# Carry copies on ScalarE, two layer-norm steps on GpSimd, and new engine orders in an eight-core two-block kernel

## The chip, the cores and the metric

The kernel runs on one Trainium2 chip, as one program on all 8 cores. Each core takes one batch row of the input (1024 tokens of 128 features, float32), and no core talks to another. The time of a run is the device time of the slowest core in microseconds. Lower is better.

## What is computed

Two blocks follow each other. Each is an adaptive layer norm, a selective state-space scan, a residual, a second adaptive layer norm, and a mixture of experts with a residual.

```python
mod = (silu(c) @ wmod).reshape(8, 6, 1, -1)              # six rows of modulation for each batch row
sa, ca, ga, sb, cb, gb = mod rows                         # ga, gb are kept away from zero
h = layernorm(x) * (1 + ca) + sa
x = x + ga * scan_block(h)
h = layernorm(x) * (1 + cb) + sb
x = x + gb * moe(h)

# block 0: conv of 4 taps, 256 channels x 16 states
dA = exp(dt * A); state = dA * state + dt * B * x; y = sum(state * C) + D * x; y = y * silu(z); y @ W_out
# moe 0: softmax router, top 2 of 8 experts (silu between two matmuls), and a gated shared expert
# block 1: conv of 3 taps, 128 channels x 16 states; here C multiplies the sum over the states
# moe 1: softmax router with bias, top 2 of 8 linear experts with bias
```

The layer norm is `(x - mean) / sqrt(var + 1e-5)`.

## The kernel before

**Tiling.** Block 0 is cut in time into 4 chunks of 256 tokens (`E0`), block 1 into 5 chunks (`E1`: 128, 256, 256, 256, 128). The 256 x 16 states of block 0 fill 16 "pairs" of 128x2x256 for each chunk, 64 pairs in all. Block 1 has 8 for each chunk, 40 in all. For each pair ScalarE makes the decay (`exp0`, L983; `exp1`, L997), then VectorE in block 0 makes `u` in PSUM (`product`, L1169) and scans twice along time (`scan0`, L1184, into the ring `h` of `HP` = 4). GpSimd multiplies the states with C (`hc`, L851) and TensorE adds them up (`sums0`). In block 1 GpSimd makes `u1` in SBUF (`u1_`, L872, a ring of `UP` = 3) and VectorE scans into `sums1` (`scan1`, L1205). The `u1` of pair q+3 may start when pair q is scanned. A scan of a later chunk starts from the last column of the chunk before: `carry0_` (L1192) and `carry1_` (L1213) copy 128x4 values for two pairs. A scan also waits until the column of its ring slot has been copied (`s_carry0`, `s_carry1`).

**Layer norms.** There are 17 of them, by position and chunk. VectorE takes `stats_` (L1130) and `aggr` (L1137), then `var_eps_` adds EPS to the variance (L1143) and negates the mean (L1144). GpSimd raises to the power -0.5 (`rstd_`, L820) and makes the shift (`shift_`, L825). ScalarE normalises (`norm`, L912), TensorE transposes (`xnT`, L1449), ScalarE applies the modulation (`hT`, L927).

**Routing.** `route` is a chain of 18 (block 0) or 17 (block 1) small VectorE operations for each chunk, each waiting for the one before. Operation 5 (block 0) or 6 (block 1) waits for ScalarE's exponential (`ex_`). `split` adds four in block 0. Later come `mix1` (L1312), eight steps for each chunk of block 1 which each wait for the one before.

**Order.** Every engine works through a list written out ahead (`tasks`, `PLANNED`, `plan`). Tasks are sorted by the numbers in `PLANNED`, and each engine then runs strictly in that order, waiting on semaphores. The same holds for SyncE, which issues all DMAs: `dt` and `dtx` of a chunk are stored to DRAM and loaded back repeated over partitions. `BANKS` deals four PSUM banks to the matmul groups. `KEEP_WARM` says how many dummy matmuls of the identity TensorE issues when it claims a bank (`keep_warm`, L1388, 84 in all, each two instructions). Another 12 of them, `warm_up` (L1402), open the program. ScalarE needs one table set for exp and ln and another for silu, so each change between them costs a table load (L890, L1027 and others).

Of the kernel before, what the change touches and what calls it, by code (L numbers as in the profile page):

```python
# [18 lines left out]
ALU = mybir.AluOpType  # L19
# [20 lines left out]
EPS = 1e-5  # L40
# [19 lines left out]
HP = 4  # L60
# [32 lines left out]
def tasks():  # L93
# [18 lines left out]
    for pos in range(4):  # L112
        for c in range(N1 if pos == 3 else N0):
            for engine, names in (("dve", "stats aggr var_eps"), ("pool", "rstd shift"), ("act", "norm hT"), ("pe", "xnT")):
                for name in names.split():
                    order[engine].append((name, (pos, c)))
# [11 lines left out]
    each("dve", "carry0", (N0 - 1) * PC0 // 2)  # L128
# [15 lines left out]
    each("dve", "carry1", (N1 - 1) * PH // 2)  # L144
# [6 lines left out]
    for f in range(2):  # L151
        for c in range(N1 if f else N0):
# [10 lines left out]
        "load": (0, 4, 9, 14, 18, 22, 27, 32, 42, 47),  # L163
        "rows0": (157, 291, 501, 715),
        "c0": (175, 327, 531, 793),
        "dt_store0": (219, 248, 349, 381, 566, 585, 787, 824),
        "dtx_store0": (236, 255, 368, 387, 579, 598, 805, 818),
        "dt_load0": (242, 279, 375, 416, 592, 616, 812, 854),
        "dtx_load0": (261, 285, 393, 410, 604, 622, 830, 840),
        "rows1": (1157, 1504, 1669, 1888, 1926),  # L170
        "b1": (1177, 1525, 1686, 1906, 1954),
        "d_store1": (1144, 1512, 1634, 1871, 1941),
        "d_load1": (1171, 1541, 1662, 1900, 1968),
        "store": (1987, 2174, 2286, 2349, 2385),
# [3 lines left out]
        "constants_rest": (71,),  # L178
        "w_conv0": (43,),
        "diag_d": (125,),  # L180
        "fold_out0": (155,),
        "fold_moe0": (161,),
        "w_conv1": (142,),
        "fold_blk1": (187,),
        "rstd": (33, 111, 117, 132, 604, 886, 1184, 1478, 993, 1295, 1498, 1727, 1547, 1845, 1924, 2137, 2191),
        "shift": (41, 124, 131, 140, 612, 893, 1192, 1485, 1012, 1303, 1511, 1745, 1553, 1852, 1931, 2145,
            2197),
        "dtx0": (222, 355, 566, 792),
        "hc": (317, 329, 343, 367, 379, 392, 404, 416, 428, 441, 453, 465, 479, 492, 505, 518, 533, 545, 578,
            590, 613, 627, 641, 653, 669, 682, 701, 714, 731, 748, 760, 779, 804, 816, 843, 857, 895, 914, 941,  # L190
            953, 975, 999, 1014, 1026, 1044, 1059, 1073, 1086, 1105, 1122, 1148, 1172, 1200, 1225, 1238, 1265,
            1283, 1309, 1322, 1342, 1359, 1371, 1392, 1405),
        "dtx1": (1139, 1504, 1626, 1863, 1935),
        "u1": (1212, 1219, 1250, 1417, 1424, 1431, 1438, 1456, 1589, 1601, 1613, 1632, 1645, 1657, 1715, 1733,
            1747, 1759, 1771, 1784, 1796, 1808, 1820, 1833, 1948, 1960, 1972, 1984, 1997, 2009, 2021, 2033,
            2046, 2052, 2059, 2066, 2073, 2090, 2097, 2104),
    },
    "act": {
        "silu_c": (42,),
        "neg_a": (65,),  # L200
        "low_rank": (172,),
        "norm": (44, 137, 144, 155, 617, 896, 1198, 1492, 1023, 1313, 1514, 1749, 1555, 1859, 1934, 2148, 2200),
        "hT": (67, 163, 167, 267, 649, 938, 1217, 1506, 1042, 1336, 1542, 1775, 1573, 1903, 1972, 2164, 2216),
        "xs0": (132, 258, 474, 690),
        "zs0": (263, 272, 579, 879),
        "xdbl0": (152, 281, 496, 710),
        "abs0": (177, 313, 523, 741),
        "softexp0": (197, 321, 531, 749),
        "softln0": (204, 331, 541, 758),
        "combT0": (855, 1157, 1364, 1589),  # L210
        "exp0": (297, 301, 305, 309, 317, 327, 336, 340, 344, 348, 352, 356, 360, 364, 368, 372, 376, 380, 384,
            388, 392, 396, 400, 404, 408, 412, 416, 420, 427, 431, 435, 439, 453, 457, 492, 499, 503, 507, 511,
            515, 519, 527, 537, 546, 550, 554, 558, 562, 597, 601, 605, 609, 613, 625, 629, 633, 641, 645, 653,
            657, 669, 673, 713, 717, 721, 725, 729, 733, 737, 745, 754, 764, 768, 772, 779, 783, 823, 827, 831,
            835, 843, 847, 858, 862, 934, 942, 946, 950, 954, 958, 962, 966, 975, 979, 1019, 1030, 1034, 1038,
            1047, 1051, 1055, 1059, 1063, 1067, 1110, 1116, 1123, 1127, 1131, 1135, 1139, 1143, 1149, 1153,
            1172, 1176, 1234, 1240, 1244, 1248, 1252, 1256, 1266, 1270, 1309, 1321, 1325, 1329),
        "silu_h": (800, 805, 883, 904, 918, 1001, 1087, 1193, 1206, 1214, 1287, 1292, 1385, 1406, 1449, 1537,
            1547, 1649, 1654, 1672),
        "xz1": (1084, 1379, 1569, 1816, 1880),  # L220
        "abs1": (1096, 1476, 1587, 1838, 1900),
        "softexp1": (1114, 1482, 1605, 1844, 1920),
        "softln1": (1120, 1488, 1612, 1851, 1926),
        "xdbl1": (1147, 1500, 1659, 1883, 1922),
# [1534 lines left out]
```

## Time and profile before

| what | value |
|---|---|
| median of 3 runs | 354.64 us (351.77 to 358.4) |
| time of the profiled execution | 351.0 us |
| its span, slowest core (core 5) | 349.2 us |
| spans of the 8 cores | 341.2 to 349.2 us |
| VectorE busy | 290.8 us (83%) |
| TensorE matmuls busy | 257.8 us (74%) |
| ScalarE busy | 192.2 us (55%) |
| GpSimd busy | 169.1 us (48%) |
| mean granted TensorE clock, core 5 | 0.784 |

A busy share says how much of the span an engine was executing. The span runs from the first to the last instruction of a core. The difference of 1.8 us between time and span lies outside the profile of the engines. Instructions of one engine overlap a little, so their durations add up to more than their busy time.

### The profile page before, as it was taken

To read this page: it belongs to the slowest core of one execution; us is meant where nothing else is said; L and a number is where in the kernel's file an instruction comes from. 1 tells how busy PE (TensorE), PEld (TensorE's weight loads), DVE (VectorE), ACT (ScalarE), POOL (GpSimd) and SP (SyncE) were. 2 spreads that over 40 slices of the span, in tenths; PEclk is the share of its full clock that TensorE was granted. 3 is DMA by queue.
4 is the path that set the end of the run, shared out by engine and by line. 5 is a ranking of instruction groups with operands and counts; after the bars stand their busy time and mean duration, and the time that the engine had idled before them with its cause. 6 is when DMAs were issued, how large, how long until landed. Compare 5 with 4: busy or idle time off the path is not lost. (4 is left out here: it accounts for less than half of the span.)

```text
span 349.2 us, 4747 instructions; the slowest of 8 cores (341.2 to 349.2 us)
## 1 busy us (share of the span) xinstructions
PE 257.8 (74%) x1366; PEld 171.3 (49%) x1366; DVE 290.8 (83%) x722; ACT 192.2 (55%) x393; POOL 169.1 (48%) x197
## 2 busy tenths in 40 slices
PE   6699996769789677956786598869165691865984
PEld 6476684336455447633674465748043461322532
DVE  1330069999999999999999999778999669997796
ACT  4226396477666757578487358784456472431300
POOL 2866127555764553465474464255754236552100
PEclk9565889756895579986799889988759698556799
DMA  6942554401630192000210000614100062000000
GB/s 145 281 105 66 179 180 159 150 4 60 200 103 4 23 267 74 3 0 0 78 33 0 0 2 1 186 44 140 59 1 0 32 198 98 0 2 0 17 16 23
DMA packets 12748, 25.58 MB, mean 73 GB/s; under 512 B 1673, under 2 KB 7473, under 8 KB 12594
## 3 DMA queue, kind: packets, MB, share of 16 engines
q1 hardware_dynamic: 12722, 25.28, 24.7%
q8 instruction: 11, 0.18, 0.2%
q14 instruction: 15, 0.12, 0.1%
HBM read 21.41 MB, written 3.87 MB: 72 GB/s over the span
## 5 line engine op out<-in xcount | busy, mean ns | idle before, releaser
L851 POOL TENSOR_TENSOR sums<-h,c_rep 128x512 f32<-128x512 f32 x64 | 80.9, 1270 | 72.6 <-DVE h L1184 66.4
L983 ACT ACTIVATE da<-dt_rep,pack_mix 128x256 f32<-128x256 f32 x128 | 57.1, 499 | 37.4 <-DVE h L1184 37.3
L1184 DVE TENSOR_TENSOR_SCAN h<-da,carry,u 128x256 f32<-128x256 f32 x96 | 67.3, 727 | 0.0
L1205 DVE TENSOR_TENSOR_SCAN sums<-da,carry,u 128x256 f32<-128x256 f32 (+1 forms) x64 | 52.0, 857 | 2.0 <-issue 1.9
L1169 DVE TENSOR_TENSOR u<-dtx_rep,b_rep 128x512 f32<-128x512 f32 x64 | 43.0, 676 | 8.6 <-DMA dtx_rep<-dtx 8.6
L1388 PE MATMUL mm<-ident 128*128 128x128 f32 x168 | 31.8, 335 | 18.5 <-DVE ddx L1157 5.2
L1388 PEld LDWEIGHTS mm<-ident 128*128 128x128 f32 x168 | 26.8, 235 | 26.9 <-DVE ddx L1157 6.0
L872 POOL TENSOR_TENSOR u<-rep 128x256 f32<-128x256 f32 (+1 forms) x24 | 23.4, 975 | 18.9 <-DVE sums L1205 18.9
L872 POOL TENSOR_TENSOR u<-dtx_rep,dt_rep 128x512 f32<-128x512 f32 x16 | 22.2, 1397 | 17.9 <-DVE sums L1205 12.0
L820 POOL TENSOR_TENSOR rstd<-var_eps,neg_half 128x2 f32<-128x2 f32 (+1 forms) x17 | 12.4, 730 | 35.1 <-DVE neg_mean L1144 35.1
L1529 PE MATMUL mm<-sums,state_sum 128*32 128x256 f32 x256 | 22.0, 473 | 9.3 <-POOL sums L851 9.2
L997 ACT ACTIVATE da<-rep,pack_mix 128x128 f32<-128x128 f32 (+1 forms) x48 | 18.5, 428 | 16.7 <-DVE sums L1205 16.6
L1542 PE MATMUL mm<-sums,state_sum 128*32 128x256 f32 (+1 forms) x160 | 14.1, 470 | 16.2 <-DVE sums L1205 16.2
L1462 PE MATMUL mm<-hA,w_conv 128*128 128x256 f32 x64 | 22.9, 519 | 3.9 <-POOL w_conv L774 3.9
L1583 PE MATMUL mm<-hB,pack_moe 128*128 128x256 f32 x80 | 23.5, 425 | 0.5 <-ACT sg L1010 0.5
L1607 PE MATMUL mm<-pack_moe,hw 128*128 128x128 f32 x144 | 21.7, 298 | 2.3 <-DVE hw L1256 2.3
L890 ACT ACT_TABLE_LOAD x18 | 23.1, 1283 | 0.3
L1607 PEld LDWEIGHTS mm<-pack_moe,hw 128*128 128x128 f32 x144 | 20.0, 211 | 5.3 <-DVE hw L1256 3.7
L1679 PE MATMUL mm<-pack_blk,hB 128*128 128x512 f32 x32 | 21.3, 794 | 0.0
L1184 DVE TENSOR_TENSOR_SCAN h<-da,u 128x256 f32<-128x256 f32 x32 | 19.4, 661 | 2.1 <-ACT da L983 2.1
L1312 DVE SCALAR_TENSOR_TENSOR x<-mm,comb,x 128x128 f32<-128x128 f32 x64 | 20.1, 345 | 1.2 <-PE mm L1679 0.7
L912 ACT ACTIVATE xn<-x,shift,rstd 128x128 f32<-128x128 f32 x32 | 14.0, 485 | 12.1 <-POOL shift L825 11.9
(179 smaller groups left out, 503.7 us busy)
## 6 DMA issues: line engine op xcount, KB each, us to landing
dt_rep<-dt SPq DMA_DIRECT2D x8, 512.0 KB, 5.4
dtx_rep<-dtx SPq DMA_DIRECT2D x8, 512.0 KB, 5.8
c_rep<-rows SPq DMA_DIRECT2D x4, 512.0 KB, 4.4
dt_rep<-d SPq DMA_DIRECT2D x4, 512.0 KB, 6.3
pack_moe<-in_moe SPq DMA_DIRECT2D x1, 1216.0 KB, 8.7
dt<-dt SPq DMA_DIRECT2D x8, 128.0 KB, 2.1
dtx<-dtx SPq DMA_DIRECT2D x8, 128.0 KB, 4.3
rep<-d SPq DMA_DIRECT2D x4, 256.0 KB, 3.8
```

Source lines behind the costliest of these rows:

```text
L851: pool.tensor_tensor(sums0[:, p % SP0, :, 0:n], h[:, p % HP, :, 0:n], v, ALU.mult).then_inc(s_hc, 1)
L872: pool.tensor_tensor(u1[:, q % UP, :, 0:n], b_rows, dtx_k.unsqueeze(1).to_broadcast([P, 2, n]), ALU.mult).then_inc(s_u1, 1)
L890: act.preload_act_table_set("natural_log_exp_and_others")
L983: ins = act.activation(da0[:, p % DP0, i, 0:n], dt_rep[:, c % 2, n * k:n * k + n], ACT.Exp, scale=a0[:, k, s:s + 1])
L1169: dve.tensor_tensor(u[:, p % UB, :, 0:n], dtx_rep[:, c % 2, n * k:n * k + n].unsqueeze(1).to_broadcast([P, 2, n]), b_rep[:, ip, :, 0:n], A ...
L1184: ins = dve.tensor_tensor_scan(h[:, p % HP, i, 0:n], da0[:, p % DP0, i, 0:n], u[:, p % UB, i, 0:n], carry0[:, ring, i:i + 1] if c else 0.0 ...
L1205: ins = dve.tensor_tensor_scan(sums1[:, q % SP1, i, 0:n], da1[:, q % DP1, i, 0:n], u1[:, q % UP, i, 0:n], carry1[:, ring, i:i + 1] if c el ...
L1388: pe.matmul(mm[:, b, 0:P], ident[:], ident[:], start=True, stop=True)
L1462: pe.matmul(v[:, CW * m:CW * m + n], w_conv0[:, k, P * m:P * m + P], hA[:, o:o + n], start=(k == 0), stop=False)
L1529: ins = pe.matmul(v[R * k:R * k + R, CW * m:CW * m + n], state_sum[:], sums0[:, (KPH * b + k) % SP0, i, 0:n], start=False, stop=(ip == IP ...
L1583: ins = pe.matmul(v[:, CW * k:CW * k + n], w1[:, 2 * j + k, :], hB[:, A0[c]:A0[c] + n], start=True, stop=True)
L1607: ins = pe.matmul(acc[:, D * i:D * i + D], src[:, P * i:P * i + P], w2[:, e, :], start=(e == 0 and i == 0), stop=(e == NE), skip_group_che ...
```

## The change

1. `carry0_` and `carry1_` (24 and 16 copies of 128x4) go from VectorE to ScalarE. What they wait for, and who waits for them, stays.
2. `var_eps_` (two instructions for each of 17 norms) goes from VectorE to GpSimd, ahead of `rstd_`.
3. `KEEP_WARM` is empty, so the 84 dummy matmuls at bank claims are gone. `warm_up` stays.
4. `PLANNED` and `BANKS` are new: every engine has another order. No other task is added or taken away.

Some of what the new order does, read from the lists. On VectorE each `route` chain of block 0 chunk 0 is in two runs, that of chunk 2 has one scan inside it, and all others stand unbroken. In block 0 `product` p+1 mostly stands right behind the second scan of pair p-1. On GpSimd `constants_rest` now comes before the first norm. On SyncE the four stores of a chunk stand ahead of its four loads, and the late loads are ordered moe0, blk1, low, mods, x_rest. On ScalarE silu and exp tasks alternate more often.

```diff
-            for engine, names in (("dve", "stats aggr var_eps"), ("pool", "rstd shift"), ("act", "norm hT"), ("pe", "xnT")):
+            for engine, names in (("dve", "stats aggr"), ("pool", "var_eps rstd shift"), ("act", "norm hT"), ("pe", "xnT")):
...
-    each("dve", "carry0", (N0 - 1) * PC0 // 2)
+    each("act", "carry0", (N0 - 1) * PC0 // 2)
...
-    each("dve", "carry1", (N1 - 1) * PH // 2)
+    each("act", "carry1", (N1 - 1) * PH // 2)
...
     "sp": {
-        "load": (0, 4, 9, 14, 18, 22, 27, 32, 42, 47),
+        "load": (1, 0, 2, 4, 3, 9, 8, 7, 5, 6),
...
     "pool": {
         "constants": (0,),
-        "constants_rest": (71,),
-        "w_conv0": (43,),
...
+        "constants_rest": (1,),
+        "w_conv0": (5,),
...
+        "var_eps": (2, 9, 13, 14, 41, 68, 94, 111, 66, 90, 113, 130, 128, 144, 150, 166, 169),
...
     "act": {
...
+        "carry0": (30, 36, 41, 46, 56, 63, 68, 73, 84, 92, 98, 104, 111, 115, 123, 129, 136, 142, 148,
+            153, 159, 171, 177, 189),
...
+        "carry1": (236, 243, 250, 261, 271, 277, 285, 288, 301, 314, 322, 323, 338, 343, 348, 356),
...
-KEEP_WARM = (0, 0, 0, 0, 0, 0, 1, 0, 0, 0, 0, 0, 0, 0, 0, 1, 15, 0, 0, 0, 0, 2, 6, 0, 0, 0, 0, 0, 0, 0, 2, 1, 0,
...
+KEEP_WARM = ()
...
+            def var_eps_(pos, c):
+                v = tiles_of(*((A1, E1) if pos == 3 else (A0, E0)), c)
+                pool.wait_ge(s_aggr[pos], c + 1)
+                pool.tensor_scalar(var_eps[:, pos, v], mean_var[:, pos, v, 1], EPS, None, ALU.add).then_inc(s_vareps[pos], 1)
+                pool.tensor_scalar(neg_mean[:, pos, v], mean_var[:, pos, v, 0], -1.0, None, ALU.mult
+                                  ).then_inc(s_vareps[pos], 1)
...
+            def carry0_(j):
+                p, n = 2 * j, E0[2 * j // PC0]
+                act.wait_ge(s_scan0, p + 2)
+                act.copy(carry0[:, p % PC0:p % PC0 + 2, :], h[:, p % HP:p % HP + 2, :, n - 1]).then_inc(s_carry0, 1)
...
+            def carry1_(j):
+                q, n = 2 * j, E1[2 * j // PH]
+                act.wait_ge(s_scan1, q + 2)
+                act.copy(carry1[:, q % PH:q % PH + 2, :], sums1[:, q % SP1:q % SP1 + 2, :, n - 1]
+                                ).then_inc(s_carry1, 1)
```

The same three functions are taken out of the VectorE block, where they stood with `dve.tensor_copy` and `dve.tensor_scalar`.

## Rows read from the trace of the kernel before

**Rows 1.** The page: span, and busy time of the engines.

```profile
span 349.2 us, 4747 instructions; the slowest of 8 cores (341.2 to 349.2 us)
PE 257.8 (74%) x1366; PEld 171.3 (49%) x1366; DVE 290.8 (83%) x722; ACT 192.2 (55%) x393; POOL 169.1 (48%) x197
```

**Rows 2.** Busy time by stretch; the number after POOL is the granted clock.

```profile
17.50:35.00 17.50, 17.50 (x58) 11.62 (x58) 3.28 (x6) 7.54 (x15) 12.01 (x20) 0.60 0.33 85
```

**Rows 3.** VectorE by line and form: busy us, mean ns, idle before.

```profile
L1205 DVE TENSOR_TENSOR_SCAN sums<-da,carry,u 128x256 f32<-128x256 f32 x48 | 43.8, 953 | 0.1
L1192 DVE COPY carry<-h 128x4 f32<-128x4 f32 x24 | 13.5, 563 | 0.0
L1143 DVE TENSOR_SCALAR var_eps<-mean_var 128x2 f32<-128x2 f32 x15 | 5.0, 339 | 0.0
L1361 DVE TENSOR_TENSOR pick<-pick,ex 128x16 f32<-128x16 f32 x7 | 4.6, 651 | 0.1
L1213 DVE COPY carry<-sums 128x4 f32<-128x4 f32 x16 | 3.2, 208 | 0.1
L1144 DVE TENSOR_SCALAR neg_mean<-mean_var 128x2 f32<-128x2 f32 x15 | 2.4, 163 | 0.0
```

**Rows 4.** Chain that ended last, in order of time: start, us, what.

```profile
331.61 0.61 DVE x L1312 x2
...
340.84 1.16 PE mm L1388 x8
...
344.10 0.36 DVE x L1312
344.46 0.02 issue
344.48 0.36 DVE x L1312
```

**Rows 5.** Timeline of block 0 from 100 us: start, us, engine, line.

```profile
101.76 2.62 POOL L851 TENSOR_TENSOR sums<-h,c_rep 128x512 f32<-128x512 f32 x2 [1.99 <-DVE h L1184]
...
103.63 0.78 DVE L1192 COPY carry<-h 128x4 f32<-128x4 f32 x1
```

**Rows 6.** Timeline of block 1 from 286 us.

```profile
286.68 4.19 POOL L872 TENSOR_TENSOR u<-dtx_rep,dt_rep 128x512 f32<-128x512 f32 x3 [1.13 <-DMA dtx_rep<-rows]
...
288.19 3.22 DVE L1205 TENSOR_TENSOR_SCAN sums<-da,carry,u 128x256 f32<-128x256 f32 x2
```

**Rows 7.** Timeline of the first 50 us.

```profile
11.68 0.10 POOL L737 MEMSET soft_eps<- 128x1 f32 x1
...
11.80 3.78 PE L1462 MATMUL mm<-hA,w_conv 128*128 128x256 f32 x8 [3.94 <-POOL w_conv L774]
...
17.34 0.91 POOL L765 TENSOR_SCALAR_AFFINE_SELECT pick_row<-pick_row 96x32 bf16<-96x32 bf16 x3
...
25.13 1.92 PE L1485 MATMUL mm<-xs,pack_mix 128*33 128x256 f32 x4
...
35.07 0.69 DVE L1151 SCALAR_TENSOR_TENSOR dt<-mm,dt 128x512 f32<-128x512 f32 x1 [9.36 <-ACT dt L970]
...
38.17 2.00 PE L1462 MATMUL mm<-hA,w_conv 128*128 128x256 f32 x8
...
47.70 2.42 DVE L1184 TENSOR_TENSOR_SCAN h<-da,u 128x256 f32<-128x256 f32 x4 [2.08 <-ACT da L983]
```

**Rows 8.** Waits of VectorE: us in total, times, longest.

```profile
DVE lgs L1340 <- PE mm L1564: 4.5, 3, 2.9
DVE y L1284 <- PE mm L1542: 3.6, 2, 3.4
DVE mm L1290 <- PE mm L1657: 2.4, 2, 2.0
```

**Rows 9.** ScalarE by line and form: busy us, mean ns, idle before.

```profile
L890 ACT ACT_TABLE_LOAD x18 | 23.1, 1283 | 0.3
L1042 ACT COPY xdbl<-mm 16x128 f32<-16x128 f32 x2 | 0.5, 238 | 0.0
```

## What the time should be, and why

> **What bounds the kernel now.** I read the page first: VectorE is busy for 290.8 of 349.2 us, and no other engine comes near it [rows 1]. The view by stretch comes second, and then the timeline: before the first scan at 47.70 us VectorE mostly waits, and from there to the end it is nearly full [rows 7]. Of the 301.5 us after 47.70 it idles for 18.5, most of it in block 1 and in the last 30 us, behind TensorE's sums, expert matmuls and logits [rows 8]. So the kernel is a head of 47.7 us, in which a chain through DMA, GpSimd, ScalarE and TensorE decides, and then the sum of VectorE's steps plus its waits. I work the change out in these terms: head, steps of VectorE, its waits for GpSimd inside instructions, its idle time.
>
> **What leaves VectorE.** Instructions of VectorE overlap: two `mix1` steps in a row take 0.61 us where one takes 0.35, so the next starts 0.26 us after the first, some 0.08 us before it ends [rows 4]. I charge each removed instruction its duration less 0.08. The copies of block 0: 13.5 - 24 x 0.08 = 11.6 us. Those of block 1: 3.2 - 16 x 0.08 = 1.9. The two steps of the norms: 5.0 + 2.4 for fifteen of them and 0.6 for the two narrow ones, 8.0 - 34 x 0.08 = 5.3 [rows 3]. About 2 us of these last fall in the head, where they are not on the path. That leaves -16.8 us after the first scan.
>
> Why does a copy of 128x4 take 563 ns on average in block 0 and 208 in block 1 [rows 3]? The timeline shows one of 0.78 us that starts at 103.63 and ends at 104.41, just after GpSimd's two `hc` end at 104.38 [rows 5]. The cheap ones take 0.15. So the copy waits until GpSimd's instruction is over, and this wait goes with it, as the instruction behind it is a `product` or a scan that reads PSUM, and those take the same time beside GpSimd or not.
>
> **What the new order adds.** Where an instruction needs the result of the one directly ahead of it, the overlap is lost. The last `mix1` steps show it: 0.36 us, 0.02 of issue, the next at 344.48, so 0.38 from start to start instead of 0.26, or 0.12 more [rows 4]. I counted such neighbours in both VectorE lists, from the waits in the code. Before there are 57: 37 in `route`, 9 in `mix1`, 4 in `split`, 7 others. After there are 277: 146 in `route`, 50 `product` steps right behind the scan that frees their buffer, 28 in `mix1`, 16 in `split`, 15 in `aggr`, 22 others. That is 220 more, some 5 of them in the head: 215 x 0.12 = +25.8 us. The lower bound is +18, if a third of them stand where VectorE would have waited anyway; the upper is +26.4. I take the whole price, since VectorE is full where most of them stand. This alone outweighs what the moved steps give.
>
> **Waits for GpSimd inside VectorE's instructions.** `route` pays too: the `pick` times `ex` step takes 651 ns on average where 0.16 is its floor [rows 3]. Over all `route` steps 21 are held, for 18 us together: 6.9 in block 0's first three chunks and 11.1 in block 1. Spread between scans, they meet a fresh `hc` each time. The new order runs them in five batches there, and a batch can meet only the `hc` of the last scan, at most 1.3 us, on average about 0.6 as three start with steps that read PSUM. So 3 us instead of 6.9, -4 (bounds -6.9 and 0). In block 1 scans themselves are held: their mean is 953 ns, against 0.72 for those that stand free, and two scans took 3.22 us while three `u1` of GpSimd took 4.19 [rows 3, 6]. GpSimd starts a `u1` whenever a pair is scanned, so what counts is what VectorE does next. I counted how often something that reads PSUM or the norm statistics covers it: of 37 releases 35 are bare before and 28 after. Scans, routes and small steps of block 1 lose about 28 us to the 35, so 0.8 each, and -5.6 us in all (bounds -12 if the uncovered ones get shorter too, +4 if batches of `route` meet a second `u1`).
>
> The Trainium skill says on its page SBUF — State Buffer, under Who interferes with whom, that VectorE and GpSimd hold a shared port pair for a whole instruction, and that ScalarE has ports of its own. The trace agrees with the first by the 0.78 us copy. By the second the copies on ScalarE would wait for nobody; no row here shows it.
>
> **The head.** The GpSimd list now runs `constants_rest` first, which took from 11.68 to 18.25 us [rows 7]. Begun at 1.8 it ends near 8.4, so the first norm is some 4 us later. `w_conv0` ends near 12.6 instead of 11.7, and TensorE has `zs0` (1.9 us at the low clock) before `xs0`, which starts near 13.9 instead of 11.80. Against that, `xdbl0` now follows `xs0` at once, where it had stood behind gate_rows, mods_b, low_rank and dummies until 25.13 (-3.3), and `dt0` comes out near 34.3 instead of 35.07. SyncE then issues four stores and c0 before the loads, so the first `dtx` load is some 1 us later after `dt0`; but ScalarE no longer has `zs0`, a table load and `xdbl0` in between, which had held the first scan back 2.08 us [rows 7]. Net -1 us, bounds -4 and +2.
>
> **Waits on others.** `cy2` waited 3.4 us for the sums [rows 8]; four `mix1` steps (2.2 us) now stand ahead of it: -2.2. The first logits of block 1 came 2.9 us late [rows 8]; from `aggr` to the logits that chain took 5.8 us, and the new order covers 3.9 of it: -1. `gate1` of chunk 1 now stands directly behind `cy1`, and such a pair cost 2.0 us in chunk 2 [rows 8]: +2. In block 0 the first residual has one scan and one product as cover for the output matmuls: +0.8. On the last chain three pieces of dummies stood, 2.4 us, the largest 1.16 [rows 4]: -2.4. GpSimd's two extra steps ahead of each `rstd` are not in the trace. The nearest are its shift (0.2 us) below and VectorE's 0.34 and 0.16 above, so 0.4 a norm, hidden by scans except at about two norms of block 1: +0.8.
>
> ScalarE pays most. Its nearest copy, 16x128, takes 238 ns [rows 9]; 40 x 0.24 = 9.5 us at most, and I take 0.2 each, 8 us. Counting changes between silu and exp in its two lists gives 36 table loads before and 50 after: 14 x 1.283 = 18 us more [rows 9]. It is busy 192 of 349 us and mostly waits for scans, so 26 us fit; its decay rings are 6 and 3 pairs deep, and at the copies the new list has 1 to 7 decays of block 0 ahead of the scan. If that cover fails all 26 are on the path. I take +1. What a held copy would hold: the decays behind it on ScalarE, and through `s_carry0` the scan two pairs on, 3.8 us later.
>
> The Trainium skill, page ScalarE: Activation LUTs, under What ACT_TABLE_LOAD costs, counts 2.66 us for a switch, drain included, which would make 37 us instead of 18. The trace shows silu work starting right behind loads of 1.28 us, so the measurement decides.
>
> **The sum.** -16.8 + 25.8 - 4 - 5.6 - 1 - 2.2 - 1 + 2 + 0.8 - 2.4 + 0.8 + 1 = -2.6 us. The profiled execution took 351.0 us with a span of 349.2, which gives a span of 346.6. Its time is 1% below the median of the runs, 354.64, so the prediction against that median is 354.64 - 2.6 = 352.0 us.
>
> **Rivals.** A measurement of this kernel can tell about 2%, or 7 us, from no change.
> First, clearly faster. The batches free VectorE of more port waits than I charge, the bound of -12 instead of -5.6, and a quarter of the neighbours fall into old waits (-6). That gives 352 - 12 = 340, and the edge of 2%, 347.5, is passed with less than half of it. For it: 18.5 us of idle time are there to be filled. Against it: the 0.12 is seen at every neighbour of the trace. Chance 0.28, centred at 343.
> Second, slower through ScalarE. In block 0's expert phase each `silu_h` now stands between decays, and costs two loads. By the rows (0.5 us a decay, 1.28 a load, 0.6 a silu) a chain from one scan to its `silu_h` takes 2.8 us against 2.7 to 4 of cover on VectorE. If every one of chunks 0 and 1 comes late by a load, 10 us are added, and it decides from 9.7 on. Half of the 26 us gives 365. For it: no slack in the counts. Against: ScalarE is idle for 157 us of the span [rows 1]. Chance 0.18.
> Third, slower through TensorE. Eight conv matmuls take 3.78 us where the granted clock was 0.60, the mix of the levels 1.2 and 2.4 GHz, and 2.00 later [rows 2, 7]. Without dummies more of them run at 1.2 GHz. My estimate is +1 for each of the five chunks of block 1, where `cy` and `gate1` wait 3.4 and 2.0 us for matmuls [rows 8], and twice that at the end, +5 more: 362. Chance 0.12. The Trainium skill's page TensorE: Matmul & The Clock Gate, Part 1, states that an idle engine falls to 1.2 GHz, which speaks for this one.
>
> My forecast, within 2%, keeps 0.42, its own range 346 to 359. Faster by over 2%: 0.29. Within: 0.43. Slower: 0.28. From 341 to 366 us about 2 in 10 are left out.
>
> **What would show it.** Dependent `route` steps 0.21 us apart in unbroken runs. VectorE's busy time near 290, no lower, though 74 instructions are gone. No copy above 0.3 us on ScalarE, and 50 table loads. The first scan between 44 and 50 us. The granted clock below 0.78. I am wrong if scans of block 0 wait for decays or for carries, or if VectorE's idle time after the first scan leaves 15 to 25 us.

## The result, and the profile after

| what | before | after |
|---|---|---|
| median of 4 runs each, same chip | 354.25 us (351.77 to 358.4) | 361.95 us (361.83 to 362.75) |
| ratio | 1 | 1.0252, 95% interval 1.0177 to 1.0328 |
| span of the slowest core | 349.2 us | 360.0 us |
| mean granted clock, by core | 0.773 to 0.796 | 0.718 to 0.726 |

Medians are over all executions of a kernel (one of b_nodummies below took 467.97 us, with conv matmuls of 0.82 us instead of 0.52, and its trace is the one that was kept, so no stages are given there), ratios over those that were not slowed on one half of the chip.

The change makes the kernel 2.5% slower, outside the forecast of 346 to 359 us. The page of the kernel after, its span and busy times, answers to [rows 1]:

```profile
span 360.0 us, 4450 instructions; the slowest of 8 cores (357.3 to 360.0 us)
PE 253.9 (71%) x1198; PEld 158.0 (44%) x1198; DVE 279.3 (78%) x648; ACT 216.1 (60%) x447; POOL 177.6 (49%) x231
```

VectorE does 74 instructions less and is busy for 11.5 us less, yet the span is 10.8 us longer. So 22 us more of it go by with VectorE doing nothing. The waits of VectorE by reason (us in all, how many, the largest) answer to [rows 8]:

```profile
DVE dt L1153 <- ACT dt L968: 17.3, 2, 15.1
DVE mm L1281 <- PE mm L1648: 6.0, 4, 2.2
DVE h L1186 <- ACT da L981: 5.7, 2, 4.3
DVE y L1275 <- PE mm L1533: 3.7, 5, 1.4
DVE mx L1335 <- PE mm L1555: 3.5, 3, 2.2
DVE lgs L1331 <- PE mm L1555: 2.9, 5, 0.9
DVE hw L1247 <- issue: 2.6, 4, 0.8
```

The one long wait of `cy` for the sums (3.4 us) is gone as forecast, but five short ones of the same total stand in its place (3.7 us against 3.6). The waits for ScalarE's `dt` and `da` are new outside the head: a `dt0` of 2.2 us and a scan `h` of 4.3 (the 1.4 beside it is the first scan's). Around them stand many waits of 0.5 to 0.9 us, such as the four at `hw0`.

Where they begin is seen in VectorE's timeline after, from 29 to 64 us (start, us, what, in brackets the idle time before it), which answers to [rows 7]:

```profile
29.32 0.69 DVE L1153 SCALAR_TENSOR_TENSOR dt<-mm,dt 128x512 f32<-128x512 f32 x1 [15.05 <-ACT dt L968]
...
33.89 0.16 DVE L1103 COPY mods<-mm 128x6 f32<-128x6 f32 x1 [3.87 <-PE mm L1411]
34.16 0.48 DVE L1139 BATCH_NORM_STATS2 stats<-x 128x6 f32<-128x128 f32 x2
...
45.73 1.26 DVE L1186 TENSOR_TENSOR_SCAN h<-da,u 128x256 f32<-128x256 f32 x2 [1.45 <-ACT da L981]
...
52.00 1.27 DVE L1186 TENSOR_TENSOR_SCAN h<-da,u 128x256 f32<-128x256 f32 x2 [4.27 <-ACT da L981]
...
63.13 0.69 DVE L1153 SCALAR_TENSOR_TENSOR dt<-mm,dt 128x512 f32<-128x512 f32 x1 [2.21 <-ACT dt L968]
```

`dt0` of chunk 0 is 5.8 us earlier than before (29.32 against 35.07), but the first scan only 2.0 (45.73 against 47.70). The second pair then waits 4.27 us for its decay. ScalarE's timeline says why:

```profile
43.95 0.88 ACT L910 ACTIVATE xn<-x,shift,rstd 128x128 f32<-128x128 f32 x2 [5.04 <-POOL shift L823]
44.74 0.89 ACT L981 ACTIVATE da<-dt_rep,pack_mix 128x256 f32<-128x256 f32 x2
45.64 1.28 ACT L936 ACT_TABLE_LOAD   x1
...
48.36 0.60 ACT L936 ACTIVATE xs<-mm 128x512 f32<-128x512 f32 x1 [1.43 <-PE mm L1455]
...
49.43 1.28 ACT L888 ACT_TABLE_LOAD   x1
50.73 0.51 ACT L981 ACTIVATE da<-dt_rep,pack_mix 128x256 f32<-128x256 f32 x1
...
55.39 0.18 ACT L1076 COPY carry<-h 128x4 f32<-128x4 f32 x1
```

Between the decays of pair 0 (44.74) and pair 1 (50.73) stand two table loads, a wait for TensorE, the silu of chunk 1 and the modulation of chunk 2. And ScalarE came to the decays of pair 0 only at 44.74, since the norm of chunk 2 (43.95) stands ahead of them and had to wait for GpSimd:

```profile
8.39 0.23 POOL L809 TENSOR_SCALAR var_eps<-mean_var 128x2 f32<-128x2 f32 x1
8.70 0.23 POOL L810 TENSOR_SCALAR neg_mean<-mean_var 128x2 f32<-128x2 f32 x1
9.01 0.72 POOL L818 TENSOR_TENSOR rstd<-var_eps,neg_half 128x2 f32<-128x2 f32 x1
...
40.36 2.61 POOL L791 TENSOR_TENSOR pack_moe<-pack_moe,gates 128x1152 f32<-128x1152 f32 x1
42.94 0.71 POOL L818 TENSOR_TENSOR rstd<-var_eps,neg_half 128x2 f32<-128x2 f32 x1
```

The moved norm steps take 0.23 us on GpSimd, start to start 0.30, so 0.6 us a norm where the prediction took 0.4. What is late is the place of the norms in the lists. The `stats` of chunk 1 stand behind `mods_b` on VectorE (34.16 above), and its norm came at 36.63; the `rstd` of chunk 2 stands behind the expert weights' gating on GpSimd.

The wait for TensorE in the middle is for the convolution of chunk 1, and it differs between the cores. The second eight matmuls of it on core 1 and on core 3, and the scans of pair 1 on core 3:

```profile
43.89 3.78 PE L1453 MATMUL mm<-hA,w_conv 128*128 128x256 f32 x8
```

```profile
43.43 2.00 PE L1453 MATMUL mm<-hA,w_conv 128*128 128x256 f32 x8
...
50.59 1.26 DVE L1186 TENSOR_TENSOR_SCAN h<-da,u 128x256 f32<-128x256 f32 x2 [2.86 <-ACT da L981]
```

On cores 3, 4 and 7 the granted clock from 35 to 47.7 us was 0.69 to 0.73; there ScalarE does not wait for these matmuls, and pair 1 waits 2.9 us. On the other five cores it was 0.50 to 0.52, so nearly all of the stretch ran at the lower level of 1.2 GHz; there ScalarE waits 1.2 to 1.5 us for them, and pair 1 waits 4.1 to 4.3. (The kernel before had 0.77 to 0.90 in this stretch.) So some 1.4 of the 4.27 us go with TensorE's clock.

To see where the 10.8 us lie, I cut VectorE's trace after the first scan three ways: durations of its instructions, gaps under 60 ns between them (negative where they overlap), and gaps over 60 ns, called idle below.

| slowest core, after minus before | us |
|---|---|
| up to the first scan | -2.0 |
| durations | -31.4 |
| gaps under 60 ns (-45.0 to -16.1) | +28.9 |
| idle (16.5 to 31.9) | +15.4 |
| sum | +10.9 |

The second cut is by stage, for VectorE, as the median of the 8 cores: the head up to the first scan; stage A from the first to the last scan of block 0 (the wait just before the first scan belongs to the head, though the prediction's 18.5 us of idle time and the 2.9 us in the expectation of b_product count it); stage B on to the last scan of block 1; and the tail C.

| kernel | head | A | B | C | span | idle A | small gaps A | idle B |
|---|---|---|---|---|---|---|---|---|
| before | 47.0 | 158.5 | 116.1 | 26.5 | 347.9 | 1.0 | -26.8 | 13.4 |
| after | 45.7 | 170.7 | 116.1 | 26.5 | 359.7 | 12.0 | -9.8 | 16.6 |

The whole loss is in block 0's scan phase: +12.2 us, which is +17.0 of small gaps and +11.0 of idle, less 15.7 of durations. Stage B is as long as before, with 3.2 us more idle time. VectorE's waits over 150 ns in stage A behind the first pairs are these, beside 0.5 us for ScalarE's silu; in the kernel before all of stage A has one such wait, of 0.5 us:

```profile
DVE hw L1247 <- issue: 1.9, 3, 0.7
DVE x L1218 <- PE mm L1544: 1.6, 2, 0.8
DVE mx L1335 <- PE mm L1555: 1.3, 2, 0.9
```

The `hw` wait at 134.78 us ends just behind TensorE's `cb` matmuls (134.05 to 134.69), so it too is a wait for TensorE. The experiments below are read in the same columns.

### The profile page after: what moved, and what is told of

The parts are those of the page before. It is cut to its first block, busy times and chain, and to the rows that moved or that the text cites. A ratio compares the mean times of both kernels' runs of the same rounds, so it can differ in the third digit from the quotient of the medians.

```text
span 360.0 us, 4450 instructions; the slowest of 8 cores (357.3 to 360.0 us)
## 1 busy us (share of the span) xinstructions
PE 253.9 (71%) x1198; PEld 158.0 (44%) x1198; DVE 279.3 (78%) x648; ACT 216.1 (60%) x447; POOL 177.6 (49%) x231
## 4 chain that ended last, share of the span: by engine, by line
DVE 31%; PE 30%; ACT 20%; issue 11%; POOL 7%; DVEq 1%; POOLq 0%; ACTq 0%
DVE h L1186 9%; DVE sums L1202 8%; ACT da L981 5%; PE mm L1670 4%; PE mm L1453 3%; ACT L888 3%; DVE x L1303 3%; POOL sums L849 3%; PE mm L1520 2%; ACT da L995 2%; PE mm L1533 2%; PE mm L1598 2%; PE mm L1555 2%; ACT L1025 1%; PE b_rep L1500 1%
## 5 line engine op out<-in xcount | busy, mean ns | idle before, releaser
L981 ACT ACTIVATE da<-dt_rep,pack_mix 128x256 f32<-128x256 f32 x128 | 55.5, 498 | 8.5 <-DVE h L1186 8.3
L870 POOL TENSOR_TENSOR u<-dtx_rep,dt_rep 128x512 f32<-128x512 f32 x16 | 23.5, 1474 | 16.0 <-DVE sums L1202 14.8
L1520 PE MATMUL mm<-sums,state_sum 128*32 128x256 f32 x256 | 24.3, 514 | 9.5 <-POOL sums L849 9.5
L1670 PE MATMUL mm<-pack_blk,hB 128*128 128x512 f32 x32 | 29.1, 1037 | 1.6 <-DVE x L1303 0.7
L1574 PE MATMUL mm<-hB,pack_moe 128*128 128x256 f32 x80 | 27.3, 482 | 2.4 <-ACT h_act L1025 1.3
L910 ACT ACTIVATE xn<-x,shift,rstd 128x128 f32<-128x128 f32 x32 | 14.1, 485 | 24.3 <-POOL shift L823 24.0
L1598 PE MATMUL mm<-pack_moe,hw 128*128 128x128 f32 x144 | 24.6, 327 | 5.8 <-DVE hw L1247 5.8
L1598 PEld LDWEIGHTS mm<-pack_moe,hw 128*128 128x128 f32 x144 | 21.6, 231 | 11.5 <-DVE hw L1247 9.4
L1440 PE MATMUL mm<-ident,xn 128*128 128x128 f32 x32 | 9.6, 397 | 20.2 <-ACT xn L910 19.5
L1574 PEld LDWEIGHTS mm<-hB,pack_moe 128*128 128x128 f32 x80 | 17.5, 238 | 8.4 <-ACT h_act L1025 2.5
L1453 PEld LDWEIGHTS mm<-hA,w_conv 128*128 128x128 f32 x64 | 15.9, 259 | 8.2 <-issue 2.3
```

The lines of the kernel that those rows point to most:

```text
L870: pool.tensor_tensor(u1[:, q % UP, :, 0:n], b_rows, dtx_k.unsqueeze(1).to_broadcast([P, 2, n]), ALU.mult).then_inc(s_u1, 1)
L981: ins = act.activation(da0[:, p % DP0, i, 0:n], dt_rep[:, c % 2, n * k:n * k + n], ACT.Exp, scale=a0[:, k, s:s + 1])
L1453: pe.matmul(v[:, CW * m:CW * m + n], w_conv0[:, k, P * m:P * m + P], hA[:, o:o + n], start=(k == 0), stop=False)
L1520: ins = pe.matmul(v[R * k:R * k + R, CW * m:CW * m + n], state_sum[:], sums0[:, (KPH * b + k) % SP0, i, 0:n], start=False, stop=(ip == IP ...
L1574: ins = pe.matmul(v[:, CW * k:CW * k + n], w1[:, 2 * j + k, :], hB[:, A0[c]:A0[c] + n], start=True, stop=True)
L1598: ins = pe.matmul(acc[:, D * i:D * i + D], src[:, P * i:P * i + P], w2[:, e, :], start=(e == 0 and i == 0), stop=(e == NE), skip_group_che ...
```

## The experiments

Two theories. **N**: the new order costs what its dependent neighbours cost, and the moves themselves are good. **W**: neighbours fall into waits that are there anyway, and what costs is how the new order lets VectorE wait, in the head above all. The rivals of the prediction, ScalarE's load (**S**) and the missing dummies with the lower clock (**C**), are tested beside them. H stands in the expectations for the waits in and right behind the head, R and L for what b_batch weighs. "Ratio" is against the kernel before on the same chip, with its 95% interval.

### The parts of the change, in the old order

**b_nodummies**: before without the 84 dummies.

```diff
-KEEP_WARM = (0, 0, 0, 0, 0, 0, 1, ...
+KEEP_WARM = ()
```

> The kernel before with KEEP_WARM empty and nothing else changed. Theory N (the new order of VectorE with its 220 more dependent neighbours is the cause of the loss): within 2 us of before, as the 2.4 us of dummies on the last chain go and some matmuls come slower. Theory C (the lower granted clock without dummies, 0.72 against 0.78, is the cause): 5 to 8 us slower, with the clock near 0.72 and VectorE waiting longer for sums, output matmuls and logits.

Measured 353.23 us, ratio 1.0026 (0.9982 to 1.007). The granted clock fell from 0.79 to 0.73 (medians over the cores) and the time did not change. In the old order the dummies and the clock that they hold up neither cost nor give anything measurable. C falls there.

**b_both**: before, with the copies on ScalarE and the norm steps on GpSimd, at their old places in time.

```diff
-    each("dve", "carry0", (N0 - 1) * PC0 // 2)
+    each("act", "carry0", (N0 - 1) * PC0 // 2)
-    each("dve", "carry1", (N1 - 1) * PH // 2)
+    each("act", "carry1", (N1 - 1) * PH // 2)
-    for engine, names in (("dve", "stats aggr var_eps"), ("pool", "rstd shift"), ...
+    for engine, names in (("dve", "stats aggr"), ("pool", "var_eps rstd shift"), ...
```

> The kernel before with the carry copies on ScalarE and the two norm steps on GpSimd, old orders and dummies kept (a moved step takes the old due time of VectorE, the norm steps that of their rstd). Theory N: VectorE loses 16.8 us of steps and no neighbour is added, so 10 to 17 us faster, near 340. Theory S (ScalarE can't take the copies, they hold its decays): within 3 us of before or slower, with VectorE waiting for decays or carries.

Measured 348.03 us, ratio 0.9825 (0.9746 to 0.9905). Stages 45.9 / 147.4 / 120.6 / 27.5. So the moves give 11.1 us in stage A, where the copies alone were priced at 11.6, and lose 4.5 in stage B, where idle goes from 13.4 to 19.1. The kernel is some 6 us faster, where N expected 10 to 17. The timeline of b_both shows one such place:

```profile
260.14 0.20 ACT L1090 COPY carry<-sums 128x4 f32<-128x4 f32 x1 [3.17 <-DVE sums L1211]
260.36 1.28 ACT L897 ACT_TABLE_LOAD   x1
261.65 0.51 ACT L1004 ACTIVATE da<-rep,pack_mix 128x256 f32<-128x256 f32 x1
...
262.92 0.75 DVE L1211 TENSOR_TENSOR_SCAN sums<-da,carry,u 128x256 f32<-128x256 f32 x1 [2.67 <-issue]
```

ScalarE stands 3.17 us at the copy, waiting for the scan. Behind it are a table load and the decays that the next scan needs, and the ring of decays in block 1 is only 3 deep. The scan starts 2.67 us late.

**b_carry**: the copies alone, all 40 on ScalarE.

```diff
-    each("dve", "carry0", (N0 - 1) * PC0 // 2)
+    each("act", "carry0", (N0 - 1) * PC0 // 2)
-    each("dve", "carry1", (N1 - 1) * PH // 2)
+    each("act", "carry1", (N1 - 1) * PH // 2)
```

> The kernel before with the carry copies alone on ScalarE, all else as before. Theory N: 13.5 us of VectorE's steps with their waits for GpSimd go, so 8 to 13 us faster. Theory S: no gain. The difference to the run with both moves is what the norm steps give: 2 to 4 us by N, less than nothing if GpSimd's longer chain to rstd decides.

Measured 348.04 us, ratio 0.9804 (0.9711 to 0.9897), idle in stage B 17.6. The same as b_both: nearly all of the gain is the copies', and the idle time of stage B too. The 2 to 4 us expected of the norm steps do not show.

**b_carry0**: only block 0's 24 copies on ScalarE.

```diff
-    each("dve", "carry0", (N0 - 1) * PC0 // 2)
+    each("act", "carry0", (N0 - 1) * PC0 // 2)
```

> The kernel before with only the copies of block 0 on ScalarE; those of block 1 stay on VectorE. Block 0's scan phase should lose 10 us as with both copies moved. If the 3 to 4 us given back in block 1 came from ScalarE's copies there (held decays with a ring of 3), 2 to 4 us faster than the run with all carries moved, near 343. If it came from the matmul chains there, the same as that run, 347.

Measured 342.76 us (342.38 to 343.92), ratio 0.9754 (0.9686 to 0.9823). Stages 46.8 / 149.4 / 116.3 / 25.1, idle in B 13.7 as before. This has the lowest median of all versions. Its interval overlaps that of b_carry; what tells the two apart is stage B, 114.9 to 117.6 us on the eight cores here and 118.7 to 120.3 in b_carry.

### The parts of the new order, put into old orders

**b_batch**: before, with each `route` chain unbroken behind the step that waits for `ex_`, and `split` behind it.

```diff
+    for f, c, first in chains:          # first = 6 (block 0) or 7 (block 1)
+        steps = [t for t in d if t is a route step >= first, or the split, of (f, c)]
+        put steps right behind route(f, c, first - 1)
```

> The kernel before with each route chain unbroken from its wait for the exponential to its end, and the split steps right behind. Theory N: some 100 more neighbours at 0.12 us cost 12 us, and up to 15 us of waits for GpSimd inside route go, so within 5 us of before. Rival R (port waits weigh more than neighbours): 5 to 10 us faster. Rival L (the batch delays the scans behind it and the units that feed on them): 5 us slower or more.

Measured 364.15 us, ratio 1.0293 (1.0218 to 1.0368). Stages 47.6 / 161.0 / 123.9 / 27.6. All `route` steps together fall from 41.6 to 32.6 us, so the batches do free VectorE of GpSimd's port, but stage B alone grows by 7.8, with small gaps, longer scans (63.2 to 65.8 us) and 4.4 us more idle time. That is more than N expected (within 5 us), and what the expectation called L.

**b_product**: before, with every `product` right behind the scan that frees its buffer.

```diff
+    for p in range(2, NP0):
+        d.remove(("product", (p,)))
+        d.insert(d.index(("scan0", (p - 2, 1))) + 1, ("product", (p,)))
```

> The kernel before with every product of block 0 put directly behind the scan that frees its buffer, nothing else moved. This adds some 60 dependent neighbours where VectorE is full (2.9 us idle in 158). Theory N: 60 x 0.115 = +7 us, 2% slower. Theory W (a neighbour's latency disappears in waits on other engines, as the run with the products moved back in the changed kernel suggested): within 2 us.

Measured 367.37 us, ratio 1.0433 (1.0334 to 1.0533). Stage A grows by 14.1 us for 62 products (it is 172.6 to 173.8 on all eight cores): 8.9 of small gaps, 2.3 of idle, 2.9 of longer instructions. 62 x 0.12 would be 7.4, so this is twice what N priced, and W falls in the old order. By form, busy us and mean ns:

```profile
L1173 DVE TENSOR_TENSOR u<-dtx_rep,b_rep 128x512 f32<-128x512 f32 x64 | 44.4, 696 | 11.3 <-DMA dtx_rep<-dtx 8.3
```

**c_product**: the same edit on b_carry0.

> The same version with every product of block 0 directly behind the scan that frees its buffer. The same edit in the kernel before cost 14 us. Theory N at its priced gap: 60 x 0.12 = 7 us slower than the 343 us version, near 350. If copies on VectorE or their waits for GpSimd made up the other half, this shows 7 and not 14; if the surplus is in waits for other engines, 14 again.

Measured 355.55 us, ratio 1.0115 (1.0062 to 1.0168), against 342.76 of b_carry0. Stage A +13.0: small gaps +8.5, durations +5.6, idle -1.1. The products by form, and one neighbour in the timeline of c_product. b_carry0:

```profile
L1174 DVE TENSOR_TENSOR u<-dtx_rep,b_rep 128x512 f32<-128x512 f32 x64 | 42.2, 677 | 8.4 <-DMA dtx_rep<-dtx 8.4
```

c_product:

```profile
L1178 DVE TENSOR_TENSOR u<-dtx_rep,b_rep 128x512 f32<-128x512 f32 x64 | 44.4, 696 | 11.6 <-DMA dtx_rep<-dtx 8.6
```

c_product, timeline:

```profile
99.29 1.39 DVE L1193 TENSOR_TENSOR_SCAN h<-da,carry,u 128x256 f32<-128x256 f32 x2
100.71 0.69 DVE L1178 TENSOR_TENSOR u<-dtx_rep,b_rep 128x512 f32<-128x512 f32 x1
```

The scan ends at 100.68 and the product starts at 100.71, where a free one starts before its forerunner ends. It takes 0.69 instead of 0.68. The price of this edit holds in both old orders, but only some 9 us of it belong to the neighbours themselves: the gaps ahead of the 62 products grow by 8.0 us and the products by 1.2, 0.15 us each. Another 3.7 are small VectorE steps over SBUF (routing, `split`, norms) that are held longer: 21 of them take over 0.25 us in stage A where b_carry0 has 12, and each of the 21 ends 25 to 41 ns after an instruction of GpSimd. The edit moved them in time against GpSimd's `hc`. The same steps grow by 3.3 us in b_product.

**c_loads**: b_carry0 with 14 more table loads of ScalarE in block 0, as many as the change adds.

```diff
+                if i == 0 and p % 4 == 3 and p < 56:
+                    act.preload_act_table_set("natural_log_exp_and_others")
```

> The old order with block 0's copies on ScalarE (the fastest version so far, 343 us), and 14 more table loads of ScalarE's exp set, one at the first decay of every fourth pair of block 0: 18 us more of ScalarE's work and nothing else. Theory S (ScalarE's extra loads reach VectorE): 5 us slower or more than that version. Theory N: within 2 us, as ScalarE has that much room in block 0.

Measured 348.02 us (344.6 to 349.54), ratio 0.9893 (0.9812 to 0.9973). That is some 5 us over b_carry0, on another chip and with a spread of 5 us. 14 loads are 18 us on ScalarE. In the profiled executions stage A is 1.7 us longer (151.1 against 149.4), with 1.5 more of idle (4.6 against 3.1). So between a tenth (stage A) and three tenths (the time) of the added load reaches VectorE, between what the two theories gave. S is neither free nor the 26 us of its bound. These loads are spread evenly over block 0; what loads cost where they stand close together, as in the new order, this does not show.

**c_nodummies**: b_carry0 without dummies.

```diff
-KEEP_WARM = (0, 0, 0, 0, 0, 0, 1, ...
+KEEP_WARM = ()
```

> The same version without the 84 dummies. In the kernel before their removal changed nothing. Theory C (the clock begins to matter once VectorE has less to do): 3 us slower or more. Otherwise within 2 us of 343.

Measured 344.13 us (343.15 to 345.6), against 342.76 with them, and 351.21 of the kernel before beside it. No change beyond what a measurement tells, with the clock down from 0.79 to 0.74. C falls here too.

### The parts of the new order, taken out of the kernel after

**a_product**: after, with the 50 products one place later, so that a scan stands between.

```diff
+    for p: swap product(p) with the scan0(p - 1, 0) behind it, where scan0(p - 2, 1) stands ahead
```

> The changed kernel with each product of block 0 that stands directly behind the scan it waits for moved one place back, behind the first scan of the next pair. 50 dependent neighbours go. Theory N: 50 x 0.115 = 5.8 us faster than the changed kernel, with the product groups overlapping again. If VectorE is held by ScalarE in block 0 anyway (theory S), under 2 us.

Measured 362.32 us, ratio 1.0279 (1.0218 to 1.034). VectorE's busy time falls from 279.3 to 273.1, the small gaps of stage A shrink by 3.8, and its idle time grows from 12.0 to 16.7. Here W holds: in this order what the neighbours cost is the cover of the next wait.

**a_head**: after, with `xs0`, `hT` and `xdbl0` of chunk 1 on ScalarE behind the decays of five pairs.

```diff
+    move("act", xs0(1), hT(0, 2), xdbl0(1), behind exp0(4, 1))
```

> The changed kernel with xs0, hT and xdbl0 of chunk 1 on ScalarE moved behind the decays of the first five pairs. In the changed kernel the second decay pair waited behind them, and VectorE stood for 4.3 us at 47.7 us. Theory H (the head's loss is this wait): 3 to 5 us faster. If the step behind it, dt0 of chunk 1, only waits longer instead (2.2 us already): no change.

Measured 366.93 us, ratio 1.0413 (1.0361 to 1.0464). The waits of VectorE:

```profile
DVE dt L1158 <- ACT dt L973: 22.9, 2, 15.1
```

`dt0` of chunk 1 now waits 7.8 us instead of 2.2. The scans of pair 1 no longer wait, but the wait has only moved, and the kernel is 5 us slower where H expected 3 to 5 faster: ScalarE has too much to do between 44 and 60 us in either order. What must change is when it can begin.

**a_head2**: after, with the norms of chunks 1 to 3 made early on all engines.

```diff
+    move("sp", load x_rest, ahead of load moe0)
+    move("dve", stats, aggr (0, 1..3), ahead of dt0(0))
+    move("pool", var_eps, rstd, shift (0, 1..3), ahead of w_conv1)
+    move("act", norm(0, 1), hT(0, 1), ahead of abs0(0))
+    move("act", xs0(1), ahead of exp0(0, 0))
+    move("pe", xnT(0, 1) ahead of spread_b(0, 0); xs0(1, .) ahead of mods_b)
```

> The changed kernel with the norms of chunks 1 to 3 of the first position made early, as in the kernel before (x_rest loaded ahead of moe0, statistics ahead of dt0, GpSimd's steps ahead of w_conv1, norm and conv of chunk 1 earlier). Theory H (ScalarE's late norm and conv of chunk 1 cost the head 4.3 + 2.2 us of VectorE's time): 5 to 7 us faster than the changed kernel, and no wait over 1 us before the 10th pair. If another chain comes late in its place: under 2 us.

Measured 360.99 us, ratio 1.0256 (1.0168 to 1.0344), so no gain in the time. Still, the median of the core spans falls from 359.7 to 354.5, stage A to 166.3, and its idle time from 12.0 to 7.7. In this execution the time is that of one core:

```profile
core 0: 354.1 us, clock 0.737
...
core 4: 360.3 us, clock 0.709
```

Core 4 in VectorE's timeline:

```profile
30.44 0.69 DVE L1167 SCALAR_TENSOR_TENSOR dt<-mm,dt 128x512 f32<-128x512 f32 x1 [14.16 <-ACT dt L982]
...
44.27 0.17 DVE L1117 COPY mods<-mm 128x6 f32<-128x6 f32 x1 [13.14 <-PE mm L1425]
...
50.58 1.26 DVE L1200 TENSOR_TENSOR_SCAN h<-da,u 128x256 f32<-128x256 f32 x2
...
61.98 0.69 DVE L1167 SCALAR_TENSOR_TENSOR dt<-mm,dt 128x512 f32<-128x512 f32 x1 [0.51 <-ACT dt L982]
```

The second `dt0` waits 0.51 us instead of 2.21, as meant. But the modulation's matmuls came 6 us later than in the kernel after on five cores (39.9 to 40.1 us against 33.9) and 9 to 10 us later on three; on this one they came last, and with them the first scan at 50.58. So the late norms are worth 4 to 5 us on the median core; that they are worth it in the time is not shown.

**a_head2p**: a_head2 with a_product's edit.

> The run before this one (norms early) and the products of block 0 moved one place back too. Theory N: with the head's waits gone, the 50 neighbours' 5.8 us show, so 4 to 6 us faster than with the early norms alone. Theory W: under 2 us.

Measured 357.77 us, ratio 1.0203 (1.0105 to 1.0302). Median span 355.6 against 354.5 of a_head2. Stage A is 1.3 us shorter with 4.0 us more idle time in it (11.7 against 7.7). The time is 3.2 us below a_head2's, between the two theories, but the intervals overlap, and over all executions the median core takes the same (355.0 against 354.9). So again the neighbours of this order mostly pay for cover.

**a_dummies**: after, with the 84 dummies back at the matmul groups that had them.

```diff
-KEEP_WARM = ()
+KEEP_WARM = tuple(old count of the group with this name, for each group)
```

> The changed kernel with the 84 dummies back, each at the bank claim of the same matmul group as in the kernel before. Theory C (the lower clock is the cause): 5 to 8 us faster than the changed kernel, clock back near 0.78. Theory N: within 3 us of it.

Measured 379.21 us, ratio 1.077 (1.0702 to 1.0837), 5% above after, at a granted clock of 0.72 to 0.76, a little higher. Neither theory expected this. VectorE's idle time after the first scan grows from 31.9 to 49.0 us, which is the whole loss. The waits of VectorE:

```profile
DVE mx L1335 <- PE mm L1555: 5.9, 4, 2.9
DVE lgs L1331 <- PE mm L1555: 5.3, 4, 3.0
DVE x L1218 <- PE mm L1662: 4.7, 3, 2.8
```

In the new order VectorE asks for matmul results as soon as they can be there, so TensorE's dummies stand on the path. Leaving them out was right for this order. It gave nothing against the old one. From 35 to 47.7 us the clock on the profiled core is 0.50 with the dummies too, so their absence is not what made it low there.

## Why the prediction was wrong

The prediction, 352.0 us and within 2%, was wrong: the kernel is slower, at 361.95 us. By its own steps, on the slowest core, with the overlap of 0.08 us that the prediction charged for each of the 66 instructions removed after the first scan, 5.3 us, moved from the small gaps to their own row:

| step | forecast | measured |
|---|---|---|
| the head | -1 | -2.0 |
| what leaves VectorE | -16.8 | -22.4 + 5.3 = -17.1 |
| waits inside instructions (ports) | -9.6 | -15.1 |
| longer instructions | 0 | +6.1 |
| 215 dependent neighbours | +25.8 | 28.9 - 5.3 = +23.6 |
| waits on others, with the dummies | -1.0 | +15.4 |
| sum | -2.6 | +10.9 |

**The step that failed is "Waits on others"**, which gave -1.0 us with ScalarE at +1. It measured +15.4. I had priced five waits that I could name in the old trace, and asked of ScalarE only whether its sum fits into 349 us. The trace after has 49 waits where before has 21. The dear ones stand in the 20 us after the first scan, where two table loads, a wait for TensorE and the next chunks' silu and modulation lie between the decays of the first pairs (waits of 4.3 and 2.2 us). In a_head2, which brings the norms forward, idle in A goes from 12.0 to 7.7, so some 4 of the 11 us there come from the late norms. Most of the rest in A are waits of 0.5 to 0.9 us for TensorE, 4.8 us together. It is what an order with little cover leaves: a_product and a_head2p, which make VectorE's work shorter, get longer waits for it. What the 14 table loads cost in this order was not tried apart, and stays open. The prediction's own signs of being wrong both came: scans of block 0 waited for decays, and the idle time of 31.9 us lies outside 15 to 25.

**What leaves VectorE**: right, for VectorE's own time (-17.1), and b_both shows it without the new order: stage A -11.1. What I missed is block 1. There the copies on ScalarE hold decays behind them, as the prediction said of a held copy, but it gave this no price. It costs stage B 4 to 6 us of idle in b_carry and b_both, and nothing in b_carry0. In the kernel after it does not show: of its waits in stage B those for TensorE are 13.2 us, those for decays 0.2.

**The neighbours**: the count was right (gaps of 0 to 60 ns after the first scan: 58 before, 267 after), and the price near: +23.6 against +25.8. From start to start it is 0.115 us, as a dependent product starts 34 ns after the scan's end and a free one 80 ns before it. But the whole effect in old orders is twice as large, 14.1 and 13.0 us for 62 products (0.21 to 0.23 each), in part because small steps are held longer by GpSimd. By a_product, in the new order the same neighbours are worth nothing, since their time is cover. So theory N holds for the direction of the change and in the old orders, W for what could be won back in the new one.

**Port waits**: right in kind, too small in size (-15.1 against -9.6). In part for this reason VectorE's busy time is 279.3 us, where the prediction looked for about 290 and no lower. `route` was held for 18.0 us before and for 2.4 after, -15.6, where I took -4 and part of the -5.6. A batch meets GpSimd almost never. The form that took 651 ns in [rows 3], and the start of two of its steps after:

```profile
L1352 DVE TENSOR_TENSOR pick<-pick,ex 128x16 f32<-128x16 f32 x7 | 1.2, 175 | 0.2
```

```profile
162.04 0.17 DVE L1335 TENSOR_REDUCE mx<-mm 128x2 f32<-128x16 f32 x1 [0.90 <-PE mm L1555]
162.25 0.17 DVE L1336 TENSOR_TENSOR lgs<-mm,mx 128x16 f32<-128x16 f32 x1
162.46 0.18 DVE L1340 SCALAR_TENSOR_TENSOR pick<-lgs,rev 128x16 f32<-128x16 f32 x1
```

They are 0.21 us apart, as forecast. The scans of block 1, which I thought would get free too, did not (986 ns against 953 in [rows 3]):

```profile
L1202 DVE TENSOR_TENSOR_SCAN sums<-da,carry,u 128x256 f32<-128x256 f32 x48 | 44.4, 986 | 0.8 <-issue 0.5 <-ACT da L995 0.2
```

**The rivals.** The second, slower through ScalarE, had the right direction and for part of the loss the right engine, but the wrong place and size: the `silu_h` steps cost VectorE 0.5 us in stage A, the first pairs 6.5. The third, through TensorE's clock, gave 362, the measured number, but by luck: it put its 10 us into block 1 and the tail, and stages B and C are as long as before. The dummies it blamed have no effect in b_nodummies and c_nodummies. Yet the clock has a part in the first pairs, the 1.4 us above. The lower granted clock of the kernel after is real, and no run explains all of it, as a_dummies brings the dummies back and reaches only 0.72 to 0.76. In stage A, where the loss lies, it is nearly the same before and after (the number after POOL's busy time is the granted clock):

```profile
47.70:206.20 158.50, 119.77 (x684) 80.97 (x682) 158.00 (x336) 105.10 (x210) 90.11 (x80) 0.78 0.23 69
```

```profile
45.70:217.30 171.60, 126.05 (x648) 79.59 (x647) 154.50 (x306) 134.94 (x263) 96.44 (x94) 0.76 0.24 70
```

In the tail it is 0.63 against 0.89, and the tail takes 26.5 us both times. Whether the clock lengthens others of the 49 waits stays open.

The table loads went as the rows had it: 50 of them, 1.28 us each, ScalarE's busy time +24 us (192.2 to 216.1). The largest group after:

```profile
L888 ACT ACT_TABLE_LOAD x25 | 32.1, 1283 | 0.4
```

In ScalarE's timeline above the decay at 50.73 starts 0.02 us after the load that ends at 50.71. The Trainium skill, page ScalarE: Activation LUTs, section What ACT_TABLE_LOAD costs, adds 1.38 us of drain to each; the trace shows none here, so the measurement decides.

## What to carry to other kernels

Price a new order by its waits, not by its sums: for each engine ask what stands between two things that the bound engine needs one after the other, above all where a pipeline starts and where a ring is 3 deep. An instruction of VectorE that needs the one right ahead of it is dear as long as VectorE is full (0.12 us by start to start; 0.21 to 0.23 with all that the edit brought along here); put one independent instruction between. Try the parts of a large change one by one, as here one of them alone (24 copies on ScalarE, in the old order) gives 2.5%, and the whole loses 2.5%.

## What the runs showed of the hardware

- A dependent `product` starts 34 ns after the scan that it waits for has ended, a free one 80 ns before. The dependent one also takes 17 to 19 ns longer (677 to 696, 676 to 693). 62 such neighbours cost stage A 2.9 to 5.6 us in durations, beside 8.5 to 8.9 in gaps. Of the durations the products take 1.2 and the scans of block 0 0.7 to 0.8; the largest part, 3.3 to 3.7, are small SBUF steps held until GpSimd's instruction ends (in b_product VectorE's copies got 2.0 us shorter at the same time).
- Small VectorE steps over SBUF are held until GpSimd's instruction ends only if they come upon it: 18.0 us in `route` when its steps are spread between scans, 2.4 when they run in batches. But the batches cost more in waits and neighbours (b_batch, +2.9%).
- A 128x4 copy takes 0.18 to 0.20 us on ScalarE, each of the 40, where on VectorE it took 0.56 on average in block 0 [rows 3]. The Trainium skill, page SBUF — State Buffer, section Who interferes with whom, says that ScalarE never waits for another engine's port. The trace agrees.
- The same dummy matmuls cost nothing in one order (1.0026) and 5% in another, so whether an engine's spare work is free is a property of the order.
- A mean granted clock of 0.73 instead of 0.79 changed the time of the old order by nothing measurable (1.0026), while 0.50 to 0.52 instead of 0.69 to 0.73 in one short stretch of the new order made a wait of VectorE 1.2 to 1.5 us longer, on five of eight cores. Where the clock is low counts for more than its mean.
